# Second attention and expert routing: TensorE's scores go first in a step, and the first expert's rows are gathered by zero-one matrices

**Profile.** How to read it: one execution, slowest core, us unless ns; L and a number is a source line. 1 busy time by engine, 2 the same in 40 slices (tenths; PEclk the granted TensorE clock), 3 DMA queues, 4 the chain that set the end, 5 groups by cost and what they waited for, 6 DMA issues and landing times.

```text
span 670.6 us, 13522 instructions
## 1 busy us (share of the span) xinstructions
PE 599.4 (89%) x4107; PEld 545.2 (81%) x4107; DVE 500.5 (75%) x1504; ACT 470.8 (70%) x1457; POOL 386.8 (58%) x744
## 2 busy tenths in 40 slices
PE   4788999999999999999999968889999885299995
PEld 4677889989989989899999966678888675299994
DVE  6898999999999999999999966847664776100011
ACT  6798999999999999999999985444232552122221
POOL 3689988887888878878777820634010144711222
PEclk8879999999999999999999985989999997599998
DMA  8851000000000000000004110667730660580000
GB/s 302 331 94 33 1 1 2 1 2 2 1 1 2 1 1 1 2 1 2 1 2 173 41 64 1 185 220 218 214 105 16 258 277 32 154 243 28 16 19 16
DMA packets 20871, 51.45 MB, mean 77 GB/s; under 512 B 3094, under 2 KB 11874, under 8 KB 18368
## 3 DMA queue, kind: packets, MB, share of 16 engines
q1 hardware_dynamic: 18688, 45.34, 20.2%
q0 software_dynamic: 2112, 5.25, 3.3%
HBM read 45.81 MB, written 7.13 MB: 79 GB/s over the span
## 4 chain that ended last, share of the span: by engine, by line
PE 64%; DVE 20%; ACT 5%; issue 5%; POOL 5%; DMA 1%; POOLq 0%; DVEq 0%; SPq 0%; ACTq 0%
PE PS L1379 10%; PE PS L1497 7%; PE PS L1406 6%; PE PS L1382 6%; PE PS L1666 6%; PE PS L1420 5%; PE PS L1677 5%; PE PS L1398 4%; PE PS L1429 4%; PE PS L1413 3%; PE PS L1542 3%; DVE heads L948 3%; DVE st L941 3%; DVE nmax L935 1%; ACT prob L621 1%
## 5 line engine op out<-in xcount | busy, mean ns | idle before, releaser
L470 POOL TENSOR_TENSOR sm<-sm,consts 128x6 f32<-128x6 f32 (+2 forms) x75 | 118.5, 1579 | 5.9
L1379 PE MATMUL PS<-WL,XQ 128*128 128x256 f32 x384 | 102.9, 303 | 5.8 <-DVE XQ L913 3.3
L621 ACT ACTIVATE prob<-PS,nmax 128x128 f32<-128x128 f32 x256 | 96.2, 458 | 7.0 <-DVE nmax L935 6.7
L1379 PE MATMUL PS<-WH,XQ 128*128 128x256 f32 x384 | 97.5, 288 | 0.0
L948 DVE TENSOR_SCALAR heads<-heads,sm 128x128 f32<-128x128 f32 x320 | 91.3, 353 | 1.4 <-POOL sm L470 1.2
L655 ACT ACTIVATE CAT<-PS,rsm 128x128 bf16<-128x128 f32 x256 | 79.2, 474 | 10.4 <-PE PS L1420 10.4
L941 DVE BATCH_NORM_STATS2 st<-heads 128x6 f32<-128x128 f32 x384 | 80.0, 276 | 2.9 <-ACT V L614 1.9
L458 POOL TENSOR_TENSOR sm<-st 128x6 f32<-128x6 f32 (+2 forms) x75 | 19.1, 254 | 108.7 <-DVE st L1195 57.4
L1379 PEld LDWEIGHTS PS<-WL,XQ 128*128 128x128 f32 x384 | 75.4, 196 | 7.6 <-DVE XQ L913 3.5
L1379 PEld LDWEIGHTS PS<-WH,XQ 128*128 128x128 f32 x384 | 75.7, 197 | 0.0
L1406 PE MATMUL PS<-KT,QT 128*128 128x128 f32 x512 | 68.8, 278 | 3.8 <-ACT prob L621 3.8
(11 more groups left out here) (210 smaller groups left out, 1574.1 us busy)
## 6 DMA issues: line engine op xcount, KB each, us to landing
WI<-wiwo SPq DMA_DIRECT2D x8, 1024.0 KB, 8.3
WO<-wiwo SPq DMA_DIRECT2D x8, 1024.0 KB, 8.2
wraw<-wqkv SPq DMA_DIRECT2D x7, 768.0 KB, 9.9
W<-w SPq DMA_DIRECT2D x3, 1408.0 KB, 7.4
WX<-wkvx SPq DMA_DIRECT2D x8, 256.0 KB, 10.4
WP<-wproj POOLq DMA_DIRECT2D x4, 512.0 KB, 5.2
WT<-wrow SPq DMA_DIRECT2D x8, 256.0 KB, 3.7
ein<-zeros SPq DMA_DIRECT2D x16, 80.6 KB, 2.2
```

Source lines behind the costliest of these rows:

```text
L470: tt(rows(8, 1), rows(9, 1), const(0, 1), ALU.pow).then_inc(hrstd, 1)
L621: last = nc.scalar.activation(prob[:, g % 2, j], pS[:, j], ACT.Exp, bias=nmax[:, g % 2, j:j + 1], accum_out=psum_[:, g % 2, j:j + 1])
L1379: mm(pP[:, at // 512, at % 512:at % 512 + 256], XQ[:, b % 2, t, k], W[:, g, k, at:at + 256], start=(k == 0 and W is WL), stop=(k == KD - 1 ...
```

**Starting point.**

| what | value |
|---|---|
| median of three runs | 671.77 us |
| profiled execution: its own time | 672.38 us |
| its span | 670.6 us |
| PE busy over the span | 599.4 us (89%) |
| second attention and routing, 524 to 575 us: PE busy | 33.56 us |
| 575 to 583.9 us: PE busy | 0.79 us, granted clock 0.50 |
| 566 to 575 us: granted clock | 0.50 |
| 583.9 to 591.5 us: granted clock | 0.61 |
| 591.5 to 601 us: granted clock | 1.00 |
| second expert's up projection starts | 596.12 us |

**Reference program.**

```python
x = x + tanh(g_xattn[0]) * L0_xattn(...)
x = x + tanh(g_ffn[0]) * L0_ffn(layernorm(x), ...)
x = x + tanh(g_xattn[1]) * L1_xattn(layernorm(x), ctx, ctx, WQ, WK, WV)
x = x + tanh(g_ffn[1]) * L1_ffn(layernorm(x), gate_weight, wi, wo)

def L1_xattn(Q, K, V, WQ, WK, WV):
    Qd = einsum('oi,bis->bos', WQ, Q)          # the token axis is contracted
    Kd = einsum('oi,bis->bos', WK, K)
    Vd = einsum('oi,bis->bos', WV, V)
    scores = einsum('bos,bot->bst', Qd, Kd) / sqrt(128) + mask
    p = softmax(scores, axis=1)
    return einsum('bos,bst->bot', Vd, p)

def L1_ffn(inputs, gate_weight, wi, wo):       # 1024 tokens, 8 experts, C = 160
    logits = tokens @ gate_weight.T
    probs = softmax(logits)
    mask = one_hot(argmax(logits), 8)
    ranks = cumsum(mask, axis=0) - 1
    mask = mask * (ranks < C)                  # tokens past an expert's room are dropped
    combine = (mask * probs)[:, :, None] * one_hot(sum(mask * ranks), C)[:, None, :]
    dispatch = einsum('tec,th->ech', combine != 0, tokens)
    eout = einsum('eci,eih->ech', gelu(einsum('ech,ehi->eci', dispatch, wi)), wo)
    return einsum('tec,ech->th', combine, eout)
```

**Patch.** In a step of the second attention TensorE now does the transposes of the probabilities, then the scores, then values and queries and keys, and after them the transposes of the normalised tile. VectorE masks the new scores before it normalises the older probabilities, and ScalarE evacuates the normalised tile last. The first chunk's routing runs one step earlier. For the first expert, VectorE compares slot numbers 1 to 160 with the first expert's column of the ranks, which gives a 128 x 160 matrix of zeros and ones for each tile (`OH`), and TensorE multiplies each normalised tile with it and accumulates the eight products in PSUM: that is the transposed block of rows that the transposes of `DIN` gave before. The rows still go through memory as well. The second expert's transposes stand ahead of the last quarter of the first expert's down projection, where they stood behind its up projection.

```diff
...
 ROW = DM + 2
 WT_BUFS = 4

-TABLE_COLS = dict(mask=3 * P, iota_e=E1, tri=P, token=NB)
+TABLE_COLS = dict(mask=3 * P, iota_e=E1, tri=P, token=NB, slot=CAP)
 NTABLE = sum(TABLE_COLS.values())


...
         ri1 = over("ri1", [P, 2, 2])

         XN = over("XN", [P, NB, DM + ROW])
+        OH = over("OH", [P, NB, CAP])
         assert at <= nc.sbuf_usable_end, at

         at = work_at
...
         BANKS = ((0, 3), (3, 3), (6, 2))
         FIRST_N3 = 4
         WARM = 12
+        FIRST_ROWS = 3
         CHUNKS = ((0, 4), (4, 7), (7, NB))

         def row_segments(j):
...
                                          accum_out=sm1[:, q, 0:1])
                     nc.scalar.activation(pr[:, q, 1:3], pr[:, q, 1:3], ACT.Exp, bias=nm1[:, q, 1:2],
                                          accum_out=sm1[:, q, 1:2]).then_inc(Z["exp1"], 1)
-                b = live(LAG_G3)
-                if b is not None:
-                    act.wait_ge(Z["n_T"], b + 4)
-                    nc.scalar.activation(NT[:, :, P * b:P * b + P],
-                                         PS[:, 6, DM * (b % 2):DM * (b % 2) + DM].rearrange("p (k s) -> p k s", k=KD),
-                                         ACT.Identity).then_inc(Z["nt_raw"], 1)
                 b = live(LAG_VT)
                 if b is not None:
                     wait(act, Z["pv1"], b - 1)
...
                     act.wait_ge(Z["qkv_done"], b + 1)
                     nc.scalar.activation(QK[:, b % 2, 0], PS[:, 0, 0:DM], ACT.Identity, scale=P ** -0.5)
                     nc.scalar.activation(QK[:, b % 2, 1], PS[:, 0, DM:2 * DM], ACT.Identity).then_inc(Z["qk_ev"], 1)
-                if n == 11:
+                b = live(LAG_G3)
+                if b is not None:
+                    act.wait_ge(Z["n_T"], b + 4)
+                    nc.scalar.activation(NT[:, :, P * b:P * b + P],
+                                         PS[:, 6, DM * (b % 2):DM * (b % 2) + DM].rearrange("p (k s) -> p k s", k=KD),
+                                         ACT.Identity).then_inc(Z["nt_raw"], 1)
+                if n == 10:
                     chunk_exp(0)

             schedule1(step1)
...
             def tokens_out(e):
                 wait(act, Z["H_done"], 3 * (e - 1))
                 act.wait_ge(Z["D_done"], e + 1)
-                nc.scalar.activation(DT[:, e % 2], PS[:, 0, 0:KD * CAP].rearrange("p (k c) -> p k c", k=KD),
+                nc.scalar.activation(DT[:, e % 2], PS[:, 0 if e else FIRST_ROWS, 0:KD * CAP].rearrange("p (k c) -> p k c", k=KD),
                                      ACT.Identity).then_inc(Z["dt_ev"], 1)

             def outputs_out(e):
...
                 dve.wait_ge(*after(f"hot{c}"))
                 nc.vector.tensor_copy(oh16[:, t0:t1], oh8[:, 1, t0:t1]).then_inc(Z["oh_b"], 1)

+            def first_rows(c):
+
+                for i in range(*CHUNKS[c]):
+                    last = nc.vector.tensor_scalar(OH[:, i], tcol["slot"], w8[:, i, 0:1], None, ALU.is_equal)
+                last.then_inc(Z["hot_rows"], 1)
+
             def chunk_slots(c):

                 t0, t1 = CHUNKS[c]
...
                 tt(w8[:, t0:t1], oh8[:, 1, t0:t1], PS[:, (0, 2, 0)[c], 8 * t0:8 * t1].rearrange("p (i e) -> p i e", e=8), ALU.mult)\
                     .then_inc(*step_of(f"mul{c}"))
                 dve.wait_ge(*after(f"mul{c}"))
+                if c == len(CHUNKS) - 1:
+                    first_rows(c)
                 nc.vector.tensor_reduce(r8[:, 2, t0:t1], w8[:, t0:t1], AX.X, ALU.add).then_inc(*step_of(f"rank{c}"))
                 dve.wait_ge(*after(f"rank{c}"))
                 nc.vector.tensor_scalar(r8[:, 3, t0:t1], r8[:, 2, t0:t1], float(CAP), float(E1 * CAP), ALU.is_gt, ALU.mult)\
...
                 dve.wait_ge(*after(f"slot{c}"))
                 nc.vector.scalar_tensor_tensor(idx[:, t0:t1], r8[:, 4, t0:t1], -1.0, r8[:, 3, t0:t1], ALU.add, ALU.add)\
                     .then_inc(Z["idx_done"], 1)
+                if c < len(CHUNKS) - 1:
+                    first_rows(c)

             def step1(n, live):
                 if n == 8:
                     nc.vector.tensor_copy(XN[:, :, DM + ROW - 1].bitcast(U32), tcol["token"])
                 if n == TPB - 1:
                     tile_norms(3)
-                b = live(LAG_SM)
-                if b is not None:
-                    q = b % 2
-                    dve.wait_ge(Z["exp1"], b + 1)
-                    nc.vector.reciprocal(ri1[:, q], sm1[:, q]).then_inc(Z["rinv1"], 1)
-                    dve.wait_ge(Z["rinv1"], b + 1)
-                    nc.vector.tensor_scalar(pr[:, q, 0], pr[:, q, 0], ri1[:, q, 0:1], None, ALU.mult)
-                    nc.vector.tensor_scalar(pr[:, q, 1:3], pr[:, q, 1:3], ri1[:, q, 1:2], None, ALU.mult)\
-                        .then_inc(Z["pn1"], 1)
                 b = live(LAG_SC)
                 if b is not None:
                     q = b % 2
...
                     nc.vector.tensor_reduce(nm1[:, q, 0:1], pr[:, q, 0], AX.X, ALU.max, negate=True)
                     nc.vector.tensor_reduce(nm1[:, q, 1:2], pr[:, q, 1:3], AX.XY, ALU.max, negate=True)\
                         .then_inc(Z["nmax1"], 1)
+                b = live(LAG_SM)
+                if b is not None:
+                    q = b % 2
+                    dve.wait_ge(Z["exp1"], b + 1)
+                    nc.vector.reciprocal(ri1[:, q], sm1[:, q]).then_inc(Z["rinv1"], 1)
+                    dve.wait_ge(Z["rinv1"], b + 1)
+                    nc.vector.tensor_scalar(pr[:, q, 0], pr[:, q, 0], ri1[:, q, 0:1], None, ALU.mult)
+                    nc.vector.tensor_scalar(pr[:, q, 1:3], pr[:, q, 1:3], ri1[:, q, 1:2], None, ALU.mult)\
+                        .then_inc(Z["pn1"], 1)
                 if live(LAG_N3) is not None and n < NB:
                     tile_norms(FIRST_N3 + live(LAG_N3))
                 b = live(LAG_PV)
...
                         last_rstd()
                 if n == 10:
                     chunk_best(0)
+                    chunk_hot(0)
                 if n == 11:
-                    chunk_hot(0)
+                    chunk_slots(0)
                 if live(LAG_N3) is not None and n >= NB:
                     tile_norms(FIRST_N3 + live(LAG_N3))
-                if n == 12:
-                    chunk_slots(0)

             schedule1(step1)

...
                 last.then_inc(Z["ranks_done"], 1)

             def step1(n, live):
+                b = live(LAG_VT)
+                if b is not None:
+                    pe.wait_ge(Z["pn1"], b + 1)
+                    wait(pe, Z["evt1"], b)
+                    for j in range(3):
+                        last = nc.tensor.transpose(PS[:, 3, P * j:P * j + P], pr[:, b % 2, j], ident[:, :])
+                    last.then_inc(Z["t1_done"], 1)
+                b = live(LAG_SC)
+                if b is not None:
+                    q = b % 2
+                    pe.wait_ge(Z["qk_ev"], b + 1)
+                    wait(pe, Z["masked"], b)
+                    mm(PS[:, 2, 0:P], QK[:, q, 1, 0:P], QK[:, q, 0, 0:P], start=True, stop=True)
+                    mm(PS[:, 2, P:3 * P], QK[:, q, 1, P:DM], QK[:, q, 0], start=True, stop=True).then_inc(Z["s1_done"], 1)
+                b = live(LAG_VT)
+                if b is not None:
+                    wait(pe, Z["v_ev"], b)
+                    for c in range(2):
+                        last = mm(PS[:, 1, P * c:P * c + P], CTX[:, b, P * c:P * c + P], WQ1[:, 2], start=True, stop=True)
+                    last.then_inc(Z["val_done"], 1)
+                b = live(0)
+                if b:
+                    queries_keys(b)
                 b = live(LAG_G3)
                 if b is not None:
                     pe.wait_ge(ln_done, 2 * NB + b + 1)
...
                         at = DM * (b % 2) + P * k
                         last = nc.tensor.transpose(PS[:, 6, at:at + P], XN[:, b, DM + P * k:DM + P * k + P], ident[:, :])
                     last.then_inc(Z["n_T"], 1)
-                b = live(LAG_VT)
-                if b is not None:
-                    q = b % 2
-                    pe.wait_ge(Z["pn1"], b + 1)
-                    wait(pe, Z["evt1"], b)
-                    for j in range(3):
-                        last = nc.tensor.transpose(PS[:, 3, P * j:P * j + P], pr[:, q, j], ident[:, :])
-                    last.then_inc(Z["t1_done"], 1)
-                    wait(pe, Z["v_ev"], b)
-                    for c in range(2):
-                        last = mm(PS[:, 1, P * c:P * c + P], CTX[:, b, P * c:P * c + P], WQ1[:, 2], start=True, stop=True)
-                    last.then_inc(Z["val_done"], 1)
-                b = live(0)
-                if b:
-                    queries_keys(b)
-                b = live(LAG_SC)
-                if b is not None:
-                    q = b % 2
-                    pe.wait_ge(Z["qk_ev"], b + 1)
-                    wait(pe, Z["masked"], b)
-                    mm(PS[:, 2, 0:P], QK[:, q, 1, 0:P], QK[:, q, 0, 0:P], start=True, stop=True)
```

(32 more changed lines are left out.)

**Outcome.** The kernel now needs 0.62% less time.

The changed kernel took 665.81 us (median of seven runs, 663.71 to 668.70), the kernel before 670.96 us in the runs beside it (667.85 to 673.63). The ratio is 0.9938 with a 95% interval of 0.9915 to 0.9960, so 2.7 to 5.7 us less. The profiled execution took 664.84 us, its span is 663.0 us.

A forecast was written before the change was run, and what follows sets the result against it. The prediction saw no full engine: a loop between engines bounds the attention's steps, then the way through memory bounds the experts. It summed 671.8 - 9.1 + 1 = 663.5 us, range 660.5 to 667 us.

The forecast's parts named there:

- the second expert's rows as the new limit: Before the second up projection: rows still go through memory, land at 585.5 us, and TensorE waits some 1.5 us for them.
- The second up projection: Second expert's first projection on TensorE: forecast to start near 587 us instead of 596.12, 9 us gained.
- residual rows: Behind the second up projection: rows 9.2 us in flight, wanted sooner, may hold TensorE another 0.5 to 2 us.
- The pace of the attention: Second attention: steps of 4.43 us become about 3.7 with the scores early, 2.5 us less over some five steps.
- The cost of the comparisons: VectorE, first expert's matrices: eight comparisons at about 0.25 us each, some 1.3 us of them delaying the last chunk.
- GpSimd's row of scatters: Scatters to memory: start about 3 us earlier, so the second expert's rows are asked for near 577.5 us.
- The first expert's start: Behind the last ranks: first expert starts near 573.3 us, 10.6 us earlier, not all of it kept.
- its up projection: First expert on TensorE: up projection takes 7.5 us, still at the low clock.
- the last tile's two products: Between ranks and first expert: one comparison, two multiplications and the evacuation take about 1.5 us.

**Why the prediction held, and which of its terms did not.**

**The main cause.** The change took the first expert's rows off the way through memory, so that the first expert's work fills the time in which the second expert's rows travel. Before, TensorE idled for 9.8 us until the rows came back, and the first expert's up projection started 59.5 us behind the first residual add, the last stage that the change does not touch; after, it starts 53.2 us behind it. What is kept of this is set by the second expert's rows, which still go through memory in a transfer of 1128.8 KB that takes 8.0 us: TensorE waits 2.37 us for them, and the second up projection starts 65.1 us behind that stage instead of 71.7. From there both kernels take the same 74.4 to 74.5 us. With only the zero-one matrices the kernel took 667.4 us beside 669.9, with only the new order of the attention's steps 668.2 beside 669.9; with both, 665.8 beside 671.0. So the order alone carries a third of the gain by the medians and the profiles, and half by the ratios.

**The forecast as a whole.** It said 663.5 us, within 660.5 to 667, with the second expert's rows as the new limit. The measured 665.81 us lies in the range. The mechanism was the one found: with two experts in the first transfer, 322.5 KB landed in 3.7 us, TensorE did not wait, the second up projection started 1.9 us earlier, and the kernel took 661.7 us. The expected gain was 8.3 us and the measured one 5.2, so the time came closer than the terms of the sum did. The second up projection was forecast 9.1 us earlier and came 6.6 us earlier. One us was set aside for residual rows and not needed, and the kernel before took 671.0 us in the runs beside it and not 671.8; both brought the time closer by luck. The sum is also written wrongly: 671.8 - 9.1 + 1 is 663.7.

**The pace of the attention was mis-sized.** The forecast took 2.5 us less for it, from steps of 4.43 us that would become 3.7. Counted from the last untouched stage, the last tile's residual add came 0.6 us earlier (38.88 to 38.26 us). I had looked only at the steps that the change shortens. They became 4.04 us, since the gate's scores now wait for an evacuation that ScalarE does last; and the early steps became longer, 3.23 us instead of 2.8 to 3.1, since the scores now stand behind the transposes of the probabilities, which wait for VectorE's scaling, and VectorE's mask waits for the scores. Putting the scores first in TensorE's step closed a loop through two engines.

**The cost of the comparisons was right, what they push was not complete.** Eight comparisons took 0.93, 0.72 and 0.30 us, 0.24 us each where 0.25 was said. The forecast let 1.3 us of them delay the last chunk and had GpSimd's row of scatters start 3 us earlier without a gap. Counted from the untouched stage, the first scatter came 1.9 us earlier (43.86 to 41.99 us). Then GpSimd waited 1.32 us for the second chunk's row indices, 1.0 us more than between two scatters back to back: the first chunk's four comparisons, 0.85 us, stand on VectorE ahead of the normalisation of the next tile, and these indices came 0.95 us later than with the new order alone (47.43 and 46.48 us). So the last scatter came only 0.65 us earlier, where it was 1.7 us earlier with the order alone, and the second expert's rows were asked for at 578.9 us instead of the forecast 577.5. Here the parts of the change take from each other.

The products of the earlier chunks, at the low clock, also stood ahead of the last ranks on TensorE: these began 0.87 us after the VectorE operation that makes their input had started, and VectorE idled 0.58 us for them. In the trace of the changed kernel this held the last scatter by only 0.13 us, since the scatters before it were late already. In two other traces with the same code up to there VectorE idled 1.45 us for those ranks and GpSimd 1.43 us ahead of the last scatter, so in those executions it did set the last scatter.

**The first expert's start was forecast 3.4 us too early** (573.3, measured 576.7; 4.4 us too early when counted from the untouched stage), and its up projection 2.9 us too long (7.5, measured 4.6). About 3.2 of the 4.4 us had passed when the last chunk's ranks were ready, by the pace, the comparisons and the wait for those ranks told above. The other 1.1 us lies behind them: from there to the start of the up projection 2.6 us passed where 1.5 was said, because the forecast counted only the last tile's two products, and those of the three tiles before it stood ahead of them. That the two errors nearly cancel was luck: TensorE came to the second expert's transposes at 584.6 us, where 584 was said.

The clock was the part not foreseen: the products with the zero-one matrices kept TensorE busy from 570 us on, and the granted clock in the stretch from 575 to 583.9 us was 1.00, the level of 2.4 GHz, where it had been 0.50, that of 1.2 GHz, behind an idle stretch. The Trainium skill, "TensorE: Matmul & The Clock Gate", Part 1, says that "the default state is throttled, and activity releases the throttle"; the two traces agree.

Could the clock be the cause of the gain? In the kernel before, with 28 small products in the gap, the first up projection took 6.29 us instead of 7.53 and the kernel 669.8 us beside 670.1. That is a ratio of 0.9986 (0.9969 to 1.0004), at most 2.1 us, and 1.2 us of the up projection in the profile. This test gave back only 1.2 of the 2.9 us. But in the changed kernel the wait for the second expert's rows hides most of the rest: with an up projection of 7.53 us TensorE would have come to the second expert's transposes at 587.5 us, an estimate from 584.6 and the 2.9 us with the down projection as it was, which is 0.6 us behind the landing of the rows at 586.9. So the clock is not the main cause.

**A term for residual rows that was not needed.** The forecast held 0.5 to 2 us for them. They landed before 598.04 us, when VectorE wrote the first expert's output, and TensorE came to the second expert's output rows at 602.6 us without a pause.

**What stays open.** The profile pair, counted from the last untouched stage, says 6.7 us, the medians 5.2. With nine small products in the 2.4 us wait the kernel took 663.4 us beside 670.1, a ratio of 0.9896, which would fit executions in which the wait costs the clock as well. With the matrices alone, a wait of 3.64 us was followed by passes at half speed, and 2.7 us were lost. But no trace of the changed kernel shows it, and in the trace with the wait filled the stretch behind the untouched stage is 0.7 us longer, not shorter, while the untouched layer ended 2.5 us earlier. With two experts in the first transfer that layer ended 2.55 us earlier as well, and 4.1 us were gained where the change of that experiment shows 1.8. Why that layer's length varies, and whether it does so by kernel or by execution, was not tested.

On the transfers, the Trainium skill, "DMA: Bandwidth & Descriptors", "Anatomy of one DMA — SWDGE (gpsimd) path", gives about 2.0 us plus the bytes at 436 GB/s, for transfers that GpSimd issues; these were issued by SyncE. Estimates from it are 2.4 us for the transfer of one expert's 161.2 KB, 2.8 us for 322.5 KB and 4.7 us for 1128.8 KB. The traces have 2.5 to 2.7, 3.7 and 8.0 us: it is near for the small one and far too low for the large one. Scatters of the residual tiles were in flight beside it, and no run separates their part. The measurement decides.

**What to carry to other kernels.**

When the first item of a pipeline is given a short cut, ask when the second one can start: its transfer becomes the limit, and its size is at once worth cutting (two experts in the first transfer brought the second up projection another 1.9 us forward here). When an order is changed for one wait, write down the loop of every engine in every phase of the pipeline, not only the slow phase, and look at what else stands in the queue of the engine that is given new work. A wait on TensorE can have two prices: the wait, and the work behind it at the low clock. Here a wait of 3.64 us had both, and one of 2.37 us only the first. And before a difference of medians is put down to an edit, look in the traces at where it lies: in the traces of two kernels here, 2.5 us lay in a layer that no edit touches.

**What the runs showed of the hardware.**

After a wait of 2.37 us in the changed kernel the granted clock stayed at 1.00, and a second up projection took 4.35 us. With the matrices alone the wait was 3.64 us, and the same projection took 5.70 us. There the granted clock went from 1.00 to 0.50 at 585.0 us, 2.5 us after TensorE's last work and while it still waited, so, if the two executions can be compared, TensorE's work in the changed kernel came back only just in time. But in the kernel before with 28 small products, which ended at 581.4 us, there were pauses of 1.30 and about 0.5 us, with four short transposes between them. Behind them the granted clock was 0.65 from 584 to 585 us and 0.50 from 585 to 587 us, and the up projection took 6.29 us, longer than the 4.61 us of one that followed a busy stretch. The length of a single pause did not decide it alone.

GpSimd's scatters of 128 rows, back to back, started 1.28 us apart (0.97 us each and 0.30 us between them), and the last one landed 2.5 to 3.0 us after its issue. An estimate from these: eight of them take about 10 us where no row index comes late.
